# A four-model graph stack on eight cores: the third layer norm's mean taken out of the weights, its variance from ScalarE's squares, and the engines' slot lists merged anew

### What is the reference?

```python
x = layernorm(x + (adj @ x) @ W0 + b0)
x = layernorm(x + gated_graph(x, adj, adj, ...))     # three steps
x = layernorm(x + attention_L2(x))                   # 8 heads, masked by adj; its output product is out @ Wo + bo
o = attention_L3(x) @ w_proj + b_proj                # 8 heads
x = layernorm(x + o + (layernorm(o) * ln_gamma + ln_beta))

def layernorm(x, eps=1e-5):                          # over the last axis, no gain, no offset
    m, v = mean(x), var(x)
    return (x - m) / sqrt(v + eps)
```

### Which lines change?

For the first attention, DVE centres the output weights `o2` and the bias `bo` over the output features in part A (`centre`, turn 2). `tB` is then a sum of two rows whose mean is zero. ScalarE squares the four blocks of `tB` with an accumulator, GpSimd takes the variance from there, and DVE scales the rows without subtracting a mean; the four `bn_stats` and four `bn_aggr` of each thread are dropped. GpSimd's addition of `bo` waits for the centring. The switch `by_squares`, true for both threads before, is dropped. All of ORDER's lists are merged anew, with new runs of slots on each engine; only three lines of the scalar list are shown of them, from the stretch around thread 1's middle norm on.

```diff
 ORDER = dict(
...
-        t0*4 s1*1 s0*2 t0*4 t1*4 s1*1 v0*8 s1*2 t0*6 t1*6 v0*8 s1*3 t1*4 v1*8 t1*4 s1*2 t1*10 0*34 v1*8 0*17 s0*1 0*3
-        s0*1 0*3 1*34 s0*1 t0*4 1*8 s0*1 1*3 s0*3 t0*4 1*3 s0*1 1*3 t0*4 s0*1 s1*1 1*3 s1*2 s0*1 1*3 s0*1 t0*6 s1*1
...
+        s0*1 s1*1 t0*4 s1*1 s0*3 t0*4 t1*4 v0*8 s1*2 t0*6 t1*6 s1*1 v0*8 s1*1 t1*4 s1*2 t1*4 s1*2 t1*4 0*22 v1*8 t1*6
+        0*20 v1*8 0*3 1*19 0*3 1*3 0*6 s0*1 0*3 1*12 s0*2 1*8 s0*1 1*3 t0*4 s0*1 1*3 s0*2 t0*4 1*3 s0*2 t0*4 s1*2 s0*1
+        s1*1 1*6 s0*1 t0*6 s1*1 t1*4 s1*2 s0*1 t0*4 s1*1 t1*4 s1*1 s0*1 t0*4 s0*1 t1*4 s0*1 s1*1 t0*4 s0*1 v0*8 s1*1
...
-        st_c, mv_c = sb("st_c", [P, 2, KT + 2, 6]), sb("mv_c", [P, 2, KT + 2, 2])
+        st_c, mv_c = sb("st_c", [P, 3, KT + 2, 6]), sb("mv_c", [P, 3, KT + 2, 2])
         ident_ws, mean_of = sb("ident_ws", [P, P], f16), sb("mean_of", [P, P], f16)
         row_parts = sb("row_parts", [P, 3, 2, D], f16)
...
         def thread(i):
             T = Thread()
             T.i = i
-            T.by_squares = i in (0, 1)
             T.by_gamma = i in (1,)
             rows = [sb(f"rows_{j}_{i}", [P, RT, D]) for j in range(2)]
             T.stA, T.mvA = sb(f"stA_{i}", [P, RT, 6]), sb(f"mvA_{i}", [P, RT, 2])
...
                     A(buf[:, t, :], bank[t][:, :], ACT.Identity, bias=bias[:, 3 + m, t:t + 1], scale=1.0).then_inc(T.S[name], 1)
                 else:
                     A(buf[:, t, :], bank[t][:, :], ACT.Copy).then_inc(T.S[name], 1)
-            if c in (OUT0 + 4, OUT0 + 5) and L == 1 and part == 0 and T.by_squares:
+            if c in (OUT0 + 4, OUT0 + 5) and L == 0 and part == 1:
+
+                j = c - OUT0 - 4
+                act.wait_ge(T.S["res_b"], j + 1)
+                for i in range(2):
+                    r = 2 * j + i
+                    A(T.sp[:, j, i, :], T.tB[:, r, :], ACT.Square, scale=1.0 / math.sqrt(D), accum_out=T.sq[:, r:r + 1]).then_inc(T.S["squares"], 1)
+            if c in (OUT0 + 4, OUT0 + 5) and L == 1 and part == 0:
                 j = c - OUT0 - 4
                 act.wait_ge(T.S["o_fill"], filled(T, "o", j))
...
                 dve.wait_ge(chunk_loaded[CHUNK_OF["o3"]], 16)
                 dve.wait_ge(rows_loaded, 16)
                 centre(dve, 0, [raw("o3")[:, t, :] for t in range(KT)] + [bp_r, bet_r], 0)
+            if T.i == 0 and s == 0 and c == 14 and part == 2:
+
+                centre(dve, 2, [raw("o2")[:, t, :] for t in range(KT)] + [bo_r], 12)
             if T.i == 0 and s == 1 and c == 4 and part == 0:
                 dve.wait_ge(rows_hi, 2)
...
                 mine = range(2 * j, 2 * j + 2)
                 if part == 0 and not T.by_gamma:
-                    if T.by_squares:
-                        dve.wait_ge(T.S["squares"], 2 * j + 2)
-                    else:
-                        dve.wait_ge(T.S["o_fill"], filled(T, "o", j))
+                    dve.wait_ge(T.S["squares"], 4 + 2 * j + 2)
                     V.tensor_tensor(T.o_g[:, 2 * j:2 * j + 2, :], T.LOW[j][:, :].rearrange("p (a b) -> p a b", a=2),
                                     gam_r.unsqueeze(1).to_broadcast([P, 2, D]), ALU.mult).then_inc(T.S["gam"], 1)
                 if part == 1:
...
                                                op0=ALU.mult, op1=ALU.add).then_inc(T.S["t_fin"], 1)
                 if part == 2 and not T.by_gamma:
                     dve.wait_ge(T.S["t_fin"], 2 * j + 2)
-                    stats(dve, T, rows_of(T.tF), T.stB, T.mvB, 3 if T.by_squares else 4, j)
+                    stats(dve, T, rows_of(T.tF), T.stB, T.mvB, 2, j)
             if k == LAYER_SLOTS - 1 and part < 2:
-                normalise(dve, T, T.x3, rows_of(T.tB), T.mvB, T.rsB, ("b_rs", "b_ln"), 0, part)
+                dve.wait_ge(T.S["b_rs"], part + 1)
+                for r in range(2 * part, 2 * part + 2):
+                    V.tensor_scalar(T.x3[:, r, :], T.tB[:, r, :], T.rsB[:, r:r + 1], None, ALU.mult).then_inc(T.S["b_ln"], 1)
             if k == 2 * LAYER_SLOTS + 3 and part < 2 and T.by_gamma:
                 r = 2 * part
                 dve.wait_ge(T.S["b_rs"], 4 + part + 1)
...
                     V.scalar_tensor_tensor(out=T.tB[:, mine, :].rearrange("p a b -> p (a b)"), in0=T.LOW[j][:, :],
                                            scalar=1.0 / WS, in1=T.xb2[:, mine, :].rearrange("p a b -> p (a b)"),
                                            op0=ALU.mult, op1=ALU.add).then_inc(T.S["res_b"], 1)
-                if L == 0 and part == 1:
-                    dve.wait_ge(T.S["res_b"], j + 1)
-                    stats(dve, T, rows_of(T.tB), T.stB, T.mvB, 2, j)
-                if L == 1 and part == 0 and not T.by_squares:
-
-                    dve.wait_ge(T.S["o_fill"], filled(T, "o", j))
-                    stats(dve, T, rows_in(T.LOW), T.stB, T.mvB, 3, j)
                 if L == 1 and part == 1:
-                    if T.by_squares:
-                        dve.wait_ge(T.S["squares"], 2 * j + 2)
+                    dve.wait_ge(T.S["squares"], 4 + 2 * j + 2)
                     dve.wait_ge(T.S["xbe"], 1)
                     V.scalar_tensor_tensor(out=T.obe[:, mine, :].rearrange("p a b -> p (a b)"), in0=T.LOW[j][:, :],
                                            scalar=1.0 / WS, in1=T.xbe[:, mine, :].rearrange("p a b -> p (a b)"),
...
             half = slice(2 * j, 2 * j + 2)
             if n == 0 and j == 0:
                 pool.wait_ge(half_s, 1)
-            seen = n - 1 if n == 4 and T.by_squares else n
+            seen = n - 2 if n == 4 else n
             pool.wait_ge(T.S["ln_mv"], RT * seen + 2 * j + 2)
             if n > n0:
                 pool.wait_ge(T.S[name], 2 * (n - n0))
...
         def pool_b(pool, T, k, part):
             if k == 0 and part == 0:
-                pool.wait_ge(rows_loaded, 16)
+                pool.wait_ge(centred, 21)
                 pool.wait_ge(T.S["a_ln"], 8)
                 pool.wait_ge(T.S["xf_fill"], 2)
                 G.tensor_tensor(T.xb2[:, :, :], T.x2[:, :, :], bo_r.unsqueeze(1).to_broadcast([P, RT, D]), ALU.add).then_inc(T.S["xb2"], 1)
             if k == LAYER_SLOTS - 2 and part < 2:
-                rstd(pool, T, T.mvB, T.veB, T.rsB, "b_rs", 2, 2, part, EPS, 1.0)
+                half = slice(2 * part, 2 * part + 2)
+                pool.wait_ge(T.S["squares"], 2 * part + 2)
+                G.tensor_scalar(T.veB[:, half], T.sq[:, half], EPS, None, ALU.add).then_inc(T.S["ln_ve"], 1)
+                pool.wait_ge(T.S["ln_ve"], 2 * 2 + part + 1)
+                G.tensor_tensor(T.rsB[:, half], T.veB[:, half], m_half[:, half], ALU.pow).then_inc(T.S["b_rs"], 1)
             if k == LAYER_SLOTS + 1 and part == 0:
                 pool.wait_ge(T.S["b_ln"], 4)
...
                 G.tensor_tensor(T.xbe[:, :, :], T.x3[:, :, :], bet_r.unsqueeze(1).to_broadcast([P, RT, D]), ALU.add).then_inc(T.S["xbe"], 1)
             if k == 2 * LAYER_SLOTS - 2 and part < 2:
                 j = part
-                if T.by_squares:
-                    half = slice(2 * j, 2 * j + 2)
-                    pool.wait_ge(T.S["squares"], 2 * j + 2)
-                    pool.wait_ge(T.S["b_rs"], 2)
-                    G.tensor_scalar(T.veB[:, half], T.sq[:, half], EPS * WS * WS, None, ALU.add).then_inc(T.S["ln_ve"], 1)
-                    pool.wait_ge(T.S["ln_ve"], 2 * 3 + j + 1)
-                    G.tensor_tensor(T.rsB[:, half], T.veB[:, half], m_half[:, half], ALU.pow).then_inc(T.S["b_rs"], 1)
-                else:
-                    rstd(pool, T, T.mvB, T.veB, T.rsB, "b_rs", 3, 2, j, EPS * WS * WS, 1.0)
+                half = slice(2 * j, 2 * j + 2)
+                pool.wait_ge(T.S["squares"], 4 + 2 * j + 2)
+                pool.wait_ge(T.S["b_rs"], 2)
+                G.tensor_scalar(T.veB[:, half], T.sq[:, half], EPS * WS * WS, None, ALU.add).then_inc(T.S["ln_ve"], 1)
+                pool.wait_ge(T.S["ln_ve"], 2 * 3 + j + 1)
+                G.tensor_tensor(T.rsB[:, half], T.veB[:, half], m_half[:, half], ALU.pow).then_inc(T.S["b_rs"], 1)
             if k == 2 * LAYER_SLOTS + 2 and part < 2 and T.by_gamma:
                 half = slice(2 * part, 2 * part + 2)
-                pool.wait_ge(T.S["squares"], 4 + 2 * part + 2)
+                pool.wait_ge(T.S["squares"], 8 + 2 * part + 2)
                 pool.wait_ge(T.S["b_rs"], 4)
                 G.tensor_scalar(T.veB[:, half], T.sqf[:, half], EPS, None, ALU.add).then_inc(T.S["ln_ve"], 1)
                 pool.wait_ge(T.S["ln_ve"], 2 * 4 + part + 1)
...
                 act.wait_ge(chunk_loaded[CHUNK_OF[m]], 16)
             if m in ("w3", "w4", "w5"):
                 act.wait_ge(w_set, {"w4": 1, "w3": 3, "w5": 4}[m])
-            if m in ("o3", "g3"):
-                act.wait_ge(centred, {"o3": 12, "g3": 21}[m])
+            if m in ("o3", "o2", "g3"):
+                act.wait_ge(centred, {"o3": 12, "o2": 21, "g3": 30}[m])
             nc.scalar.activation(W_hi[:, k], raw(m), ACT.Copy, scale=SCALE[m]).then_inc(w_hi_s, 1)
             if m == "g3":
```

(39 more changed lines are left out.)

### What did one profiled run look like?

The page is one execution under the profiler, slowest core; times in us unless marked ns, Lnnn a source line. Parts: engine busy times, 40 slices in busy tenths (PEclk is TensorE's granted clock), DMA queues, the critical chain, the costliest instruction groups (busy, mean ns, idle before and its releaser), DMA issues. The chain is left out here.

```text
span 260.8 us, 6129 instructions; the slowest of 8 cores (257.3 to 260.8 us)
## 1 busy us (share of the span) xinstructions
PE 241.5 (93%) x2228; PEld 163.2 (63%) x2228; DVE 209.1 (80%) x586; ACT 177.9 (68%) x474; POOL 52.7 (20%) x72
## 2 busy tenths in 40 slices
PE   6796999999999999999999999998989799999890
PEld 6685655445464644744556877886666478788670
DVE  2479985966667579986998999999799679999992
ACT  3535776575766356446499999994369869999442
POOL 2029203030110703023161000002027000001162
PEclk9999999999999999999999999999999979999996
DMA  6898000123110030000423300000242410000004
GB/s 144 243 332 296 18 0 0 21 63 60 20 41 22 20 74 9 0 1 3 151 91 121 124 4 3 3 3 3 83 141 82 147 37 4 3 0 4 3 3 162
DMA packets 18383, 16.54 MB, mean 63 GB/s; under 512 B 9904, under 2 KB 16176, under 8 KB 18224
## 3 DMA queue, kind: packets, MB, share of 16 engines
q1 hardware_dynamic: 18352, 16.14, 20.5%
HBM read 6.69 MB, written 1.05 MB: 30 GB/s over the span
## 5 line engine op out<-in xcount | busy, mean ns | idle before, releaser
L771 ACT ACTIVATE p_sb<-sp,s_min 128x256 f32<-128x256 f32 x128 | 63.5, 504 | 5.3 <-DVE s_min L1031 5.2
L1031 DVE CUSTOM_DVE_ANT_0 sp<-bank,neg_mask 128x256 f32<-128x256 f32 x128 | 47.8, 419 | 6.4 <-issue 5.4
L616 PE MATMUL bank<-ident,p_sb 128*128 128x128 f32 x256 | 36.2, 275 | 0.8 <-DVE pt L1057 0.5
L616 PEld LDWEIGHTS bank<-ident,p_sb 128*128 128x128 f32 x256 | 28.9, 141 | 3.8 <-DVE pt L1057 1.4
L1113 POOL TENSOR_TENSOR keep<-tz,hF 128x512 f32<-128x512 f32 x12 | 15.4, 1296 | 64.3 <-ACT tz L705 64.3
L586 PE MATMUL bank<-ks,qs 96*128 96x256 f16 x128 | 24.5, 280 | 3.1 <-DMA ks<-k_lo 2.4
L281 PE MATMUL bank<-af_hi,W_hi 128*128 128x512 f16 x72 | 27.3, 379 | 0.0
L282 PE MATMUL bank<-af_hi,W_lo 128*128 128x512 f16 x72 | 27.3, 379 | 0.0
L1057 DVE COPY pt<-bank 128x512 f32<-128x512 f32 x40 | 26.7, 684 | 0.6 <-PE bank L616 0.4
L771 ACT ACTIVATION_READ_ACCUMULATOR p_sb<-sp,s_min 128x1 f32 x128 | 25.2, 197 | 0.0
L286 PE MATMUL bank<-af_lo,W_hi 128*128 128x512 f16 x72 | 21.4, 379 | 0.0
(11 more groups left out here) (161 smaller groups left out, 566.4 us busy)
## 6 DMA issues: line engine op xcount, KB each, us to landing
raw_b<-in_weights SPq DMA_DIRECT2D x1, 2304.0 KB, 17.0
qs<-q_hi SPq DMA_DIRECT2D x16, 128.0 KB, 2.3
ks<-k_hi SPq DMA_DIRECT2D x16, 128.0 KB, 2.3
raw_a<-in_weights SPq DMA_DIRECT2D x3, 512.0 KB, 9.8
rows<-in_x SPq DMA_DIRECT2D x4, 256.0 KB, 7.8
raw_a<-in_weights SPq DMA_DIRECT2D x4, 256.0 KB, 8.5
qs<-q_lo SPq DMA_DIRECT2D x8, 128.0 KB, 2.3
ks<-k_lo SPq DMA_DIRECT2D x8, 128.0 KB, 2.3
```

What stands on the lines that cost most here:

```text
L616: last = nc.tensor.transpose(bank[:, i * P:(i + 1) * P], T.p_sb[:, u % 3, j, m * P:(m + 1) * P], ident[:, :])
L771: nc.scalar.activation(T.p_sb[:, u % 3, j, :], T.sp[:, u % 3, j, :], ACT.Exp, bias=T.s_min[:, u % 3, j:j + 1], scale=-1.0, accum_out=T.sum ...
L1031: V.tensor_tensor_reduce(out=T.sp[:, u % 3, j, :], in0=T.SC[:, j * N:(j + 1) * N], in1=neg_mask[:, L, r % KT, :], scale=1.0 / (WS * WS), s ...
```

### How fast was the old version?

| what | value |
|---|---|
| median of 3 runs | 262.2 us (261.67 to 262.22) |
| the profiled execution's own time | 262.68 us |
| its span, slowest core (2) | 260.8 us |
| spans of the 8 cores | 257.3 to 260.8 us |
| PE busy | 241.5 us (93%) |
| DVE busy | 209.1 us (80%) |
| ACT (ScalarE) busy | 177.9 us (68%) |
| POOL (GpSimd) busy | 52.7 us (20%) |
| mean granted TensorE clock, core 2 | 0.986 |

### What did the forecast say?

The prediction took TensorE, busy for 93% of the span, to bound the kernel. Its sum was 262.2 - 0.8 - 0.3 - 0.4 = 260.7 us, with 0.2 us given back: 260.9 us, between 258.9 and 262.9 us.

### Did it help?

The kernel needs nearly the same time, 0.49% less.

The changed kernel takes 260.83 us (median of 8 runs, 260.62 to 261.63) against 262.31 us (median of 8 runs, 261.67 to 290.49); the ratio is 0.9951 with a 95% interval of 0.9932 to 0.9971, so 1.3 us less by the ratio, 0.8 to 1.8 us by its interval. In some executions of any of these kernels, as in the one of 290.49 us, some cores get a lower TensorE clock and the whole takes longer; all ratios leave these out. The two medians differ by 1.5 us. The profiled execution has a span of 258.8 us on its slowest core, and 256.8 to 258.8 us over the cores.

What follows compares the result with a forecast made beforehand.

Steps and rivals of the forecast that it cites:

- Gap in thread 0's norm: TensorE's 1.18 us idle around thread 0's middle norm, partly ended by DVE's queued copies; 0.8 us was expected back.
- Gap in thread 1's norm: TensorE's 0.65 us idle around thread 1's middle norm; 0.3 us was expected back from taking work off DVE.
- The hole at 203 to 208 us: TensorE's 1.94 us wait for thread 1's keys; an earlier start of thread 1's second attention should save 0.4 us.
- The new lists: The newly merged slot lists of the engines: 0.2 us given back, raising the forecast from 260.7 to 260.9 us.
- The centring: Three more DVE blocks in part A, an estimated 2.5 us, with almost nothing of it expected in the end time.
- ScalarE, thought to have room: At the middle norms ScalarE takes four squares, some 2.3 us per thread, while busy only 4.10 of 8.00 us.
- The slower way of the forecast: Squares delay ScalarE's exponentials and copies, TensorE waits about 1 us in each norm; end near 263.3 us; chance of slower 0.23.
- The tail: The end of the kernel, expected to stay as before, with no term in the sum.

### Why was the prediction right, and where its steps missed?

The forecast was 260.9 us and the kernel took 260.83 us. The direction and the main mechanism were right. That the sum agrees to 0.1 us is luck: two of its terms for the gaps missed by 0.1 and 0.3 us, the one for the new lists was wrong in kind, and four amounts of 0.2 to 0.9 us, in both directions, were not in it.

**The main cause.** DVE no longer makes the statistics of the two middle norms, and the engines' lists are laid out for that. With the statistics put back alone, unused, the kernel took 1.0016 of the time before in place of 0.9951, so under these lists they are worth 1.7 us, where the whole change gained 1.3 us (0.8 to 1.8). TensorE was then idle for 1.83 us around thread 0's norm, not for 0.42. The value products of the other thread wait for copies that stand on DVE behind the norm (1.26 us with the statistics, 0.41 us without). The Trainium skill, in the page "DVE: scalar operands, raw-bit mode, write accounting and state across instructions", section "Flops that outlive an instruction", says that the DVE's queue is a single one that runs in order; the traces agree, as work that nobody waits for delays the copies behind it.

**Gap in thread 0's norm, counted at 0.8 us.** Right in size: TensorE's idle time went from 1.17 to 0.42 us. The reason given, copies that queue behind the norm on DVE, was right as well, but it is not enough: with the new computation under the old lists the gap stayed at 1.13 us though DVE was idle for 2.2 of 9 us. TensorE then waited for a copy of ScalarE's and for the squares behind it.

**Gap in thread 1's norm, counted at 0.3 us.** 0.78 to 0.61 us, so 0.17 us.

**The hole at 203 to 208 us, counted at 0.4 us because thread 1's attention starts earlier.** The size was too small and the reason wrong. The second attention lost 0.70 us of idle time (1.15 to 0.45), but thread 1's last transposition starts no earlier (196.2 us against 196.0 as a mean of the cores). The old computation with the new lists closes the hole as well (0.47 us): the new list of TensorE puts products of thread 1's rows ahead of the score unit that waits for the keys, so they have landed by then. The new computation with the old lists has 0.71 us, less than before, but the hole differs from core to core there (0.2 to 1.0 us, and 0.4 to 1.9 us before) and no run tells whether this 0.4 us is more than scatter. On core 2 before, the clock also fell to 0.88 after the hole.

**The new lists, counted at 0.2 us of loss.** This was the step that failed. They are not a small correction added to the change. With the old computation the new lists cost 3 us (ratio 1.0117); with the new computation the old lists give nothing (0.9994); only together is it 0.9951. Between the two kernels with the new computation, the new lists take 0.7 us of idle time out of thread 0's norm, 0.3 us out of the second attention and 0.2 us out of its output products, and bring 0.5 us into the first attention.

**The centring, counted at nothing.** True of the changed kernel (part A 110.09 us with it and without), but not for the reason given, that DVE has 2.99 us free in that window. Under the old lists, with the same free time, it cost 0.8 us, since TensorE waited 0.78 us for a product that stood behind it on DVE. Under the new lists nothing waits there. Its estimate of 2.5 us does not follow from its own terms, which make 2.9 us; the nine instructions took 2.3 us.

**ScalarE, thought to have room as it was busy 4.10 of 8.00 us.** Its cost for the squares was overcounted, 2.3 us for a thread where they take 1.6 us, as each read of the accumulator overlaps the next square. But the room wasn't there: four squares more at thread 0's norm gave TensorE 1.4 us more idle time, through the variance and so the rows. The slower way of the forecast, squares that hold TensorE with 1 us at each norm, did not come about, as TensorE waits for DVE and not for ScalarE in thread 0's norm; but there it was near.

**The tail, counted as before.** It was 9.39 us and is 8.91 us as a mean of the cores, 0.5 us of the 1.2 us by which the mean span of the two profiled executions differs. Its last instructions are the same, and what differs is how long the last stores take to land: from the last compute instruction to the end it is 3.7 us in both profiles with the old computation and 2.9 to 3.3 us in the six with the new one, under either lists. That is open, as no run separates it from the rest of the computation.

**Not counted.** The output products of the second attention lost 0.2 us of TensorE's idle time. Up to the end of part A TensorE idled 0.9 us more, and in the first attention 0.5 us more; the first of these is within what the cores of one execution differ by (1.9 to 3.2 us).

The Trainium skill, in the page "Perfetto Trace Analysis", section "Optimization Strategies", advises to work on those engines for which the matrix engine waits while it is idle. Here the trace agrees only in part: DVE was such an engine (0.7 us before the value products), and taking 2 us from it still shortened that gap by only 0.04 us until the lists had moved with it.

### What carries over to other kernels?

When each engine walks a fixed list, a change of the computation and a new merge of the lists are one change: price them together. Here the new computation alone gave nothing (0.9994), the new lists alone a loss (1.0117), and both together 0.9951. Idle time of an engine inside a stretch is no proof of room; what counts is whether the next thing that TensorE waits for stands behind the new work. To price work that was taken away, put it back with nobody reading it; to price room, double the work that was added.

### What did the runs show of the hardware?

- A square of 128x256 with an accumulator starts every 0.40 us on ScalarE, although the activation takes 0.404 us and the read of the accumulator another 0.19 us: the read overlaps the square before it and the one behind it. The forecast had added the two.
- One core of eight before had the granted clock at 0.88 at 210 to 220 us, after a hole of 1.94 us in which it waited for a DMA; the core with a hole of 1.6 us at the same place stayed at 1.00. A mean of 0.88 between the levels of 1.2 and 2.4 GHz says that part of the stretch ran at the lower one. No run here separates the hole from other causes of it.
